# Expert layer of a routed block: second product in full fp32, weights read in place, slots written out

**Trace summary.** How to read it: one execution, slowest core, us unless ns; L and a number is a source line. 1 busy time by engine, 2 the same in 40 slices (tenths; PEclk the granted TensorE clock), 3 DMA queues, 4 the chain that set the end, 5 groups by cost and what they waited for, 6 DMA issues and landing times. The chain is left out here.

```text
span 2913.0 us, 47631 instructions
## 1 busy us (share of the span) xinstructions
PE 2399.1 (82%) x17050; PEld 1824.6 (63%) x17050; DVE 1806.3 (62%) x4397; ACT 1252.1 (43%) x3131; POOL 1012.0 (35%) x1322
## 2 busy tenths in 40 slices
PE   7888277878588888885879898898877888988988
PEld 4555267877445454553667667686656676766766
DVE  4555277877475656564855857658556576585755
ACT  1221033434465555553543734537336245373362
POOL 1111332322434333322551614416127144162441
PEclk9888689999789887877889999899988999998988
DMA  2222510100201010002100000000030000000000
GB/s 101 76 76 76 208 41 26 32 25 27 78 5 50 12 44 17 30 3 72 56 16 15 1 15 15 16 15 1 1 111 2 30 15 23 22 1 30 15 2 29
DMA packets 79352, 104.35 MB, mean 36 GB/s; under 512 B 6749, under 2 KB 71473, under 8 KB 78641
## 3 DMA queue, kind: packets, MB, share of 16 engines
q1 hardware_dynamic: 74560, 91.02, 9.4%
q0 software_dynamic: 3072, 8.39, 0.8%
q10 hardware_dynamic: 1520, 2.31, 0.2%
HBM read 63.56 MB, written 37.62 MB: 35 GB/s over the span
## 5 line engine op out<-in xcount | busy, mean ns | idle before, releaser
L1040 DVE TENSOR_REDUCE c_cnmax<-cbank 128x1 f32<-128x384 f32 (+3 forms) x384 | 206.0, 594 | 109.4 <-PE cbank L1231 90.5
L1586 POOL TENSOR_SCALAR l_probs<-l_probs,l_rinv 128x256 f32<-128x256 f32 (+1 forms) x512 | 222.0, 451 | 133.5 <-DVE l_rinv L1678 132.4
L1570 POOL TENSOR_TENSOR l_work<-l_work 128x512 f32<-128x512 f32 x64 | 82.7, 1292 | 460.7 <-DVE l_work L1654 459.8
L1844 ACT ACTIVATE l_probs<-l_probs,l_nmax 128x256 f32<-128x256 f32 (+1 forms) x512 | 239.0, 474 | 0.0
L1140 ACT ACTIVATE c_cprobsT<-cbank 128x384 f32<-128x384 f32 (+1 forms) x384 | 180.5, 522 | 100.4 <-PE cbank L1257 99.7
L1673 DVE CUSTOM_DVE_ANT_0 l_probs<-l_bank,mask 128x256 f32<-128x256 f32 (+1 forms) x512 | 169.0, 386 | 39.7 <-PE l_bank L1960 26.4
L577 POOL TENSOR_TENSOR m_w_low<-w,m_w_high 128x1024 fp32r<-128x1024 f32 x39 | 106.0, 2718 | 241.5 <-DVE m_w_high L597 241.5
L1920 PE MATMUL l_bank<-l_part,l_w_high 128*128 128x512 f32 (+1 forms) x288 | 127.2, 442 | 41.5 <-DVE l_yT L1744 41.5
L1890 ACT ACTIVATE l_v<-l_bank,l_b 128x512 f32<-128x512 f32 (+1 forms) x96 | 66.0, 688 | 220.9 <-PE l_bank L1922 220.9
L961 POOL TENSOR_SCALAR_AFFINE_SELECT c_cprobsT<-c_cprobsT 128x256 f32<-128x256 f32 x256 | 99.3, 410 | 168.8 <-ACT c_cprobsT L1140 166.6
L1960 PE MATMUL l_bank<-l_kT,l_flipped 64*128 64x256 f32 (+1 forms) x1024 | 156.0, 428 | 0.0
(11 more groups left out here) (263 smaller groups left out, 6807.2 us busy)
## 6 DMA issues: line engine op xcount, KB each, us to landing
w<-in_W1T SPq DMA_DIRECT2D x8, 1024.0 KB, 6.6
w<-in_W2T SPq DMA_DIRECT2D x8, 1024.0 KB
l_came<-y_d SPq DMA_DIRECT2D x16, 512.0 KB, 4.3
a_came<-in_X SPq DMA_DIRECT2D x10, 512.0 KB, 5.7
xs_d<-zrow SPq DMA_DIRECT2D x8, 640.0 KB, 9.7
m_xs<-xs_d SPq DMA_DIRECT2D x39, 128.0 KB, 2.1
ys_d<-m_y SPq DMA_DIRECT2D x39, 128.0 KB, 1.7
x_d<-a_x SPq DMA_DIRECT2D x8, 512.0 KB, 4.5
```

The source lines that it names most:

```text
L1040: dve.tensor_reduce(nmax[:, c % 2, qt, s, i:i + n], S, AX, ALU.max, negate=True).then_inc(nmax_ready[s], 1)
L1586: pool.tensor_scalar(probs[s][:, held(u), h, 0:n], probs[s][:, held(u), h, 0:n], rinv[s][:, u, h:h + 1], 1.0, ALU.mult, ALU.mult)\
L1844: act.activation(probs[s][:, held(u), h, 0:n], probs[s][:, held(u), h, 0:n], ACT.Exp, bias=nmax[s][:, u, h:h + 1], scale=-1.0, accum_out=r ...
```

**Starting point.**

| what | value |
|---|---|
| median time, 3 executions | 2906.99 us (2906.6 to 2911.79) |
| the profiled execution | 2914.65 us, its span 2913.0 us |
| mean granted TensorE clock in it | 0.889 |
| TensorE busy | 2399.1 us (82%) |
| VectorE busy | 1806.3 us (62%) |
| ScalarE busy | 1252.1 us (43%) |
| GpSimd busy | 1012.0 us (35%) |
| second products of the expert stage, first start | 387.7 us |
| second products of the expert stage, last start | 729.3 us |

**Task.**

```python
logits = xf @ Wr.T + br
expert_idx = jnp.argmax(logits, axis=-1)
h = jax.nn.relu(jnp.einsum('td,efd->etf', xf, W1) + b1[:, None, :])
y = jnp.einsum('etf,edf->etd', h, W2) + b2[:, None, :]
out = y[expert_idx, jnp.arange(xf.shape[0])]
```

**Patch.** h stays in fp32 as ScalarE leaves it, and w2 is read where it lies, at an address that TensorE computes from a register with the slot's owner. The three fp32r products become one fp32 product of 8 matmuls. GpSimd has no work in the stage, ScalarE no second pass over h. The loop of 3 x 13 slots becomes 39 slots written out in one block. x has 4 buffers for 3, and the small copy of b1 comes behind that of w1.

```diff
-SLOT_LOOPS = 3
-PER_LOOP = SLOTS // SLOT_LOOPS
...
-        XB = 3
+        XB = 4
...
-        h_low = nc.alloc_sbuf_tensor_at("m_h_low", [P, 2, FC, P], F32R, offset=h_offset)
-        h_high = sb("h_high", [P, FC, P], F32R)
...
-        w2_high_part = nc.alloc_sbuf_tensor_at("m_w2_high", [P, 2, FC, D], F32R, offset=g.xn2_offset + 2 * W * 4)
-        w2_low_part = sb("w2_low", [P, 2, FC, D], F32R)
...
-        with nc.Fori(0, SLOT_LOOPS) as loop:
-            with nc.Block() as block:
...
+        def owner_of(eng, j):
+
+            return eng.value_load(g.owner[0:1, j:j + 1], min_val=0, max_val=EXPERTS - 1)
+
+        with nc.Block() as block:
...
+            @block.vector
+            def _(dve):
+                owner = [None] * 2
+
+                def stage_w1(j):
+                    owner[j % 2] = owner_of(dve, j)
+                    e = bass.ds(owner[j % 2], 1)
+                    if j >= 2:
+                        dve.wait_ge(h_ready, 2 * (j - 1))
+                    dve.tensor_copy(w1s[j % 2].unsqueeze(1), g.w1[:, e]).then_inc(w1_staged, 1)
+                    dve.tensor_copy(b1s[:, j % 2, :].unsqueeze(1), g.b1[:, e, :]).then_inc(w1_staged, 1)
+
+                def finish(j):
+                    dve.wait_ge(y_psum, j + 1)
+                    if j >= 2:
+                        dve.wait_ge(y_out[j % 2], 16 * (j // 2))
+                    dve.tensor_tensor(y[:, j % 2, :].unsqueeze(1), y_bank[j % 2][:, 0:D].unsqueeze(1),
+                                      g.b2[:, bass.ds(owner[j % 2], 1), :], ALU.add).then_inc(y_ready, 1)
+
+                dve.wait_ge(g.w1_in, 16 * (EXPERTS + 1))
+                dve.wait_ge(g.w2_in, 16 * (EXPERTS + 1))
+                stage_w1(0)
+                for j in range(SLOTS):
+                    if j + 1 < SLOTS:
+                        stage_w1(j + 1)
+                    finish(j)
...
+            @block.tensor
+            def _(pe):
+                owner = [None] * 2
...
+                def up(j):
+                    owner[j % 2] = owner_of(pe, j)
+                    pe.wait_ge(xT_ready, j + 1)
+                    pe.wait_ge(w1_staged, 2 * j + 1)
+                    if j >= 2:
+                        pe.wait_ge(h_ready, 2 * (j - 1))
...
+                def down(j):
+                    pe.wait_ge(h_ready, 2 * (j + 1))
+                    if j >= 2:
+                        pe.wait_ge(y_ready, j - 1)
+                    for f in range(FC):
+                        w = g.w2[:, bass.ds(owner[j % 2], 1), f, :].rearrange("p e n -> p (e n)")
+                        last = pe.matmul(y_bank[j % 2][:, 0:D], hT[:, j % 2, f, :], w, start=f == 0, stop=f == FC - 1)
+                    last.then_inc(y_psum, 1)
+
+                flip(0)
+                pe.wait_ge(g.w1_in, 16 * (EXPERTS + 1))
+                pe.wait_ge(g.w2_in, 16 * (EXPERTS + 1))
+                for j in range(SLOTS + 1):
+                    if j + 1 < SLOTS:
+                        flip(j + 1)
+                    if j < SLOTS:
+                        up(j)
+                    if j:
+                        down(j - 1)
```

More of the change, by code:

```diff
@@ L410, in keep @@
         return self.ctx.enter_context(self.nc.sbuf_tensor(name, shape, dt))
-SLOT_LOOPS = 3
-PER_LOOP = SLOTS // SLOT_LOOPS
-assert PER_LOOP * SLOT_LOOPS == SLOTS
 def phase_route(nc, g):
@@ L526, in sem @@
             return sems[-1]
-        XB = 3
+        XB = 4
         xs = sb("xs", [P, XB, D])
         xsT = sb("xsT", [P, 2, DC, P])
-        h_offset = -(-nc.sbuf_base // 32) * 32
         hT = sb("hT", [P, 2, FC, P])
-        h_low = nc.alloc_sbuf_tensor_at("m_h_low", [P, 2, FC, P], F32R, offset=h_offset)
-        h_high = sb("h_high", [P, FC, P], F32R)
         y = sb("y", [P, 2, D])
@@ L548, in phase_experts @@
         x_in = [sem(f"xs_in{i}") for i in range(XB)]
[L549 to L552, removed]
+        xT_psum, xT_ready, w1_staged = sem("xT_psum"), sem("xT_ready"), sem("w1_staged")
+        h_psum, h_ready, y_psum, y_ready = sem("h_psum"), sem("h_ready"), sem("y_psum"), sem("y_ready")
@@ L553, in phase_experts @@
         y_out = [sem(f"y_out{i}") for i in range(2)]
         sem_range = range(sems[0].num, sems[-1].num + 1)
-        N = PER_LOOP
-        with nc.Fori(0, SLOT_LOOPS) as loop:
-            with nc.Block() as block:
[L559 to L686, removed]
-                    def up(j):
-                        pe.wait_ge(xT_ready, j + 1)
-                        pe.wait_ge(w1_staged, 2 * (j + 1))
-                        if j >= 2:
-                            pe.wait_ge(h_done, 2 * (j - 1))
-                        for h in range(2):
-                            for f in range(4):
-                                for c in range(DC):
-                                    last = pe.matmul(h_bank[2 * (j % 2) + h][:, f, :], w1s[j % 2][:, c, (4 * h + f) * P:(4 * h + f + 1) * P],
-                                                     xsT[:, j % 2, c, :], start=c == 0, stop=c == DC - 1)
-                            last.then_inc(h_psum, 1)
-                    def down(j):
-                        pe.wait_ge(h_ready, 2 * (j + 1))
-                        pe.wait_ge(w2_staged, j + 1)
-                        pe.wait_ge(w2_rest, j + 1)
-                        if j >= 2:
-                            pe.wait_ge(y_ready, j - 1)
-                        for f in range(FC):
-                            y_out_bank, h_hi, w_hi = y_bank[j % 2][:, 0:D], h_high[:, f, :], w2_high_part[:, j % 2, f, :]
-                            pe.matmul(y_out_bank, h_hi, w_hi, start=f == 0, stop=False)
-                            pe.matmul(y_out_bank, h_hi, w2_low_part[:, j % 2, f, :], start=False, stop=False)
-                            last = pe.matmul(y_out_bank, h_low[:, j % 2, f, :], w_hi, start=False, stop=f == FC - 1)
-                        last.then_inc(y_psum, 1)
-                    flip(0)
-                    for j in range(N + 1):
-                        if j + 1 < N:
-                            flip(j + 1)
-                        if j < N:
-                            up(j)
-                        if j:
-                            down(j - 1)
-            nc.all_engine_barrier(sems_to_clear=sem_range)
@@ new lines, in owner_of, with _, store, xT_out @@
+        def owner_of(eng, j):
+            return eng.value_load(g.owner[0:1, j:j + 1], min_val=0, max_val=EXPERTS - 1)
+        with nc.Block() as block:
+            @block.sync
+            def _(sp):
+                def store(j):
+                    sp.wait_ge(y_ready, j + 1)
+                    sp.dma_start(g.ys_d[j * P:(j + 1) * P, :], y[:, j % 2, :]).then_inc(y_out[j % 2], 16)
+                for j in range(SLOTS):
+                    if j >= XB:
+                        sp.wait_ge(xT_psum, j - XB + 1)
+                    sp.dma_start(xs[:, j % XB, :], g.xs_d[j * P:(j + 1) * P, :]).then_inc(x_in[j % XB], 16)
+                    if j >= XB:
+                        store(j - XB)
+                for j in range(SLOTS - XB, SLOTS):
+                    store(j)
+                for k in range(2):
+                    sp.wait_ge(y_out[k], 16 * ((SLOTS - k + 1) // 2))
+            @block.vector
[17 more added lines that the diff above has]
+                stage_w1(0)
+                for j in range(SLOTS):
+                    if j + 1 < SLOTS:
+                        stage_w1(j + 1)
+                    finish(j)
+            @block.scalar
+            def _(act):
+                def xT_out(j):
+                    act.wait_ge(xT_psum, j + 1)
+                    if j >= 2:
+                        act.wait_ge(h_psum, 2 * (j - 1))
+                    act.activation(xsT[:, j % 2].rearrange("p c n -> p (c n)"), xT_bank[j % 2][:, 0:DC * P], ACT.Copy)\
+                       .then_inc(xT_ready, 1)
+                xT_out(0)
+                for j in range(SLOTS):
+                    if j + 1 < SLOTS:
+                        xT_out(j + 1)
+                    act.wait_ge(w1_staged, 2 * (j + 1))
+                    if j >= 2:
+                        act.wait_ge(y_psum, j - 1)
+                    for h in range(2):
+                        act.wait_ge(h_psum, 2 * j + h + 1)
+                        for f in range(4):
+                            last = act.activation(hT[:, j % 2, 4 * h + f, :], h_bank[2 * (j % 2) + h][:, f, :], ACT.Relu,
+                                                  bias=b1s[:, j % 2, 4 * h + f:4 * h + f + 1])
+                        last.then_inc(h_ready, 1)
+            @block.tensor
+            def _(pe):
+                owner = [None] * 2
+                def flip(j):
+                    pe.wait_ge(x_in[j % XB], 16 * (j // XB + 1))
+                    if j >= 2:
+                        pe.wait_ge(xT_ready, j - 1)
+                    for c in range(DC):
+                        last = pe.transpose(xT_bank[j % 2][:, c * P:(c + 1) * P], xs[:, j % XB, c * P:(c + 1) * P], g.ident[:])
+                    last.then_inc(xT_psum, 1)
```

(21 more changed lines are left out.)

**Estimate beforehand.** The prediction took VectorE's new order to bound the kernel, the w1 copy lying open each slot. Slots of 3.74 + 3.65 + 2.28 = 9.67 us against 8.21, two restarts gone, gave some 23 us more: forecast 2932 us, range 2908 to 2970.

**Effect.** New time over old: 1.0166, so slower.

The changed kernel takes 2957.39 us in the median of 4 runs (2947.06 to 2966.14), the kernel before 2906.88 beside it (2906.6 to 2911.79): a ratio of 1.0166, 95% interval 1.0142 to 1.019. The change makes the kernel about 50 us, or 1.7%, slower. In the later comparisons the kernel before itself came out between 2906.18 and 2925.4 us, median 2918.7 in 13 runs; against that median the change is 38.7 us slower.

A forecast was written before the change was run, and what follows sets the result against it.

The forecast's parts named there:

- the open chain: Expert stage, each slot: the next first product waits for bias add, register read and copy of w1, 2.28 us.
- the sum: Expert stage: 3.74 + 3.65 + 2.28 = 9.67 us a slot against 8.21; with two restarts gone, some 23 us more.
- VectorE as what sets the pace before: Expert stage before: VectorE sets the pace, slots 8.21 us apart, TensorE waiting 1.3 to 1.5 us per slot for h_low.
- The first product at 3.74 us in every slot: Expert stage after the change: the first product's 16 matmuls of 128 columns still take 3.74 us in each slot.
- Two restarts worth 30 us: Expert stage: the two loop restarts, which cost about 30 us before, fall away.

**Why the prediction was right in its direction, and short in its size.**

The kernel is slower because VectorE copies w1 for the slot after next only when it has added the bias of the slot that TensorE has just finished. The copy, which in the kernel before was done while TensorE worked, now lies open between every second product and the next first product, and the wait of 2.02 us that it leaves lowers TensorE's clock for nearly every second first product (16 of 37). In the profiles the stage grew from 358.44 to 401.36 us: 16.5 us more with the open chain at full clock, and another 26.5 by the clock. Full fp32 and the weights read in place are not the cause: with the copy alone put ahead of the add, the changed kernel took 2839.16 us, 0.9728 of the kernel before, and the stage 290.94 us instead of 401.36.

*The open chain: right.* The prediction summed a slot as 3.74 us for the first product, 3.65 for the second and 2.28 for the chain through bias add, register read and copy, 9.67 in all. At full clock a slot takes 9.50: from one product to the next 3.64, then 3.62, then 2.24. The register read adds 0.34 us beyond the add, where 0.4 had been put. The second product starts 3.46 us ahead of the next transposes instead of 2.93, 0.53 longer and not 0.85, but that difference is no term of the sum. With matmuls filled into the wait, which leaves the chain and takes the clock's falls away, the stage is 16.5 us longer than before; the prediction had 23.

*VectorE as what sets the pace before: half right.* In the kernel before VectorE too stood 0.95 us in a steady slot, 60.7 us in all, until TensorE had ended the second product. What set the pace there was a ring through both engines: second product, bias add, splitting of w2 and h, next second product.

*The first product at 3.74 us in every slot: this step failed.* It took TensorE's clock as it was in the kernel before, where TensorE waited 1.3 to 1.5 us in a slot of 8.21 and every steady first product took 3.74. In the changed kernel it stands 2.02 us, and 16 of 37 first products took 5.44 us instead of 3.81, with a granted clock of 0.50 from 519 to 520 us, within one of them, and of 1.00 over the next first product. Filling the wait with eight matmuls whose result nobody reads brought every steady first product to 3.81 us and the stage down by 26.5 us. Against the stage of 290.94 us with the copy put ahead, the open chain at full clock makes 84.0 us and the clock 26.5.

The kernel before had shown the sign. At the end of each turn of its loop TensorE waits longer than in a steady slot:

```profile
479.67 0.39 PE L709 MATMUL y_bank<-m_w_high,m_h_high 128*128 128x256 f32 x1 [2.91 <-DVE m_h_low L608]
...
486.35 0.39 PE L709 MATMUL y_bank<-m_w_high,m_h_high 128*128 128x256 f32 x1 [2.05 <-DVE m_h_low L608]
```

Both second products that begin here take 4.63 us, where the steady ones take 3.10, and the granted clock over each of them is 0.63.

The Trainium skill, in TensorE: Matmul & The Clock Gate, section "Loop structure matters more than you think", says that whether matmuls run warm is set by the loop nest, and has VectorE copying a result out of PSUM as harmless where the next matmuls follow at once. The trace agrees in the kernel with the copy put ahead (add beside the next product, clock 1.00), and shows the other case in the change, where the next matmuls wait for VectorE.

*Two restarts worth 30 us: overstated, and not what writing out the slots is worth.* The 341.6 us that the prediction read as first to last second product run to the last matmul on line 709 of the last product, at 729.3. That product starts here:

```profile
725.29 0.39 PE L709 MATMUL y_bank<-m_w_high,m_h_high 128*128 128x256 f32 x1 [2.05 <-DVE m_h_low L608]
```

From start to start (387.70 to 725.29) it is 337.6 us, 25.6 more than 38 x 8.21; with that reading the sum's own terms give some 27 us more than before, not 23. The 25.6 fit the two restarts read one by one, from the last first product of a turn to the third one after it: they take 12.9 and 12.8 us more than three steady slots. With the loop put back into the changed kernel they cost 6.3 and 6.7 us, against slots at full clock, and the stage grew by 9.3 us only; the total times of the two don't differ beyond their intervals.

*What the prediction left out.* The profiled run of the change lost another 12.8 us ahead of the stage, in code that the change doesn't touch: the router's matmuls took 6.76 us there instead of 3.95, at a granted clock of 0.50 instead of 0.91. Three other kernels with the same code ahead of the stage didn't show it in their profiles. The four times of the change lie in two pairs, near 2949 and near 2965; that this attention phase makes the pairs, and also the spread of the kernel before from 2906 to 2925, is likely but was not traced, since only one run of each has a profile.

The terms of the sum give 2907 + 23 = 2930 us, 2 below the forecast of 2932, which missed by 25 us. That is about the size of the clock's part in the stage, 26.5, but by luck: in the profiles the chain came 6.5 us below its 23, and 12.8 us more ahead of the stage and 4.3 less behind it nearly cancel that.

**What to carry to other kernels.**

Where two buffers rotate, fill the next one ahead of the work that waits for the product just running; here that order of two VectorE tasks was worth 110.4 us of a stage of 401.36, between two kernels with the same products. When a change shortens an engine's work, look at what it now waits for, and put the clock into the sum: of those 110.4 us, 26.5 came back as soon as matmuls whose result nobody reads filled the wait and the clock stayed up. And before judging a new form of arithmetic by a total time, run it with the old order of the other engines.

**What the runs showed of the hardware.**

In the changed kernel waits of 2.02 us in slots of 9.50 us lowered TensorE's clock in nearly every second slot: first products at 5.44 us start at 517.59, 538.22, 558.85 and 579.48, with one at 3.81 between each two of them. In the kernel before, waits of 1.3 to 1.5 us in slots of 8.21 never did, and waits of 2.91 and 2.05 us at the end of each turn were each followed by a second product of 4.62 or 4.63 us instead of 3.10.

The same matmuls can run at either level of the clock. The router's matmuls took 3.95 and 6.76 us in two profiles of one and the same code, starting 0.02 us apart, at granted clocks of 0.91 and 0.50. The Trainium skill, in TensorE: Matmul & The Clock Gate, section "What's actually happening", calls the number of slow matmuls after a kernel's start "run-variable". The router's two rows, some 84 us into the kernel, show the like.

Eight full fp32 matmuls of 256 columns run from 522.86 to the next transposes at 526.32, 0.43 us each, against 0.117 from one fp32r matmul to the next in the kernel before, 3.7 to one. The Trainium skill, in FP8 and Floating Point Precision, section "TensorE Precision Notes", counts four passes for true fp32. The trace comes near. Three fp32r products of the same shape, 24 matmuls from 515.64 to the next transposes at 518.57, are thus only 0.53 us a slot shorter than the one full fp32 product (2.93 against 3.46).
